# A decoder layer on eight cores: y's sums a slot later, a quarter of the gate product ahead of the loop, one-pass transposes, w1's sum in two columns

### Which function is being tuned?

```python
proj = einsum('blh,eh->bel', x, Win); hs, gate = proj[:, :512], proj[:, 512:]
hs = silu(causal_conv4(hs) + bconv)
dt_in, Bm, Cm = split(einsum('bdl,pd->blp', hs, Wx))       # 128, 16, 16 columns
dt = softplus(dt_in @ Wdt + bdt)
h[t] = exp(A * dt[t]) * h[t-1] + dt[t] * Bm[t] * hs[t]     # 512 channels x 16 states
y = (h @ Cm + hs * D) * silu(gate)
x = layernorm(x + y @ Wout)
x = layernorm(x + x @ softmax(query @ key))                # query, key from ctx
h = silu(bitlinear(x, W1)); x = layernorm(x + bitlinear(h, W2))
# bitlinear: activations rounded to 127 steps of their row's maximum,
# weights to -1, 0, 1 times mean(abs(w))
```

### What was edited?

y is summed one slot later for steps 0 to 11, with steps 11 and 12 both at slot 16; after that the lag is four slots as before. The gate's product is split into quarters (half of the columns, half of the contraction), the first ahead of the loop, the other three at slot 3; bank 5 instead of bank 6 takes dt3 for that. The four products with the identity that add ident or vT into PSUM become transposes. The absolute sum of w1 was made in four columns by VectorE, the last of them in the loop; now VectorE makes one column of three quarters ahead of the loop, and ScalarE a second at slot 6. Some work changes slots: w1's mean from 4 to 6 (TensorE) and 5 to 7 (VectorE), w1's scaling from 9 and 10 to 14 and 15, its signs from 15 and 19 to 17 and 20, w2's first scaling from 22 to 23, C times gate from 22 to 17, wg from 31 to 29, z's first gating from 12 to 14.

```diff
--- before.py
+++ after.py
@@ -63,8 +63,8 @@
     ["proj2", "uT0", "q2T0"],
     ["proj3", "q2T1"],
     ["dt1", "uT2", "y1", "y3"],
-    ["bc", "y0", "y2", "acc0"],
-    ["dt0", "dt3", "gate", "g2T", "energy", "vT", "acc1"],
+    ["bc", "dt3", "y0", "y2", "acc0"],
+    ["dt0", "gate", "g2T", "energy", "vT", "acc1"],
     ["dt2", "uT1", "wsum1", "qk", "wsum2", "zT0", "attT", "zT1", "zT2", "wg", "zT3", "qT", "down"],
 ]
 BANK = {name: bank for bank, names in enumerate(BANK_USES) for name in names}
@@ -81,16 +81,22 @@
 LAG_Y = 4
 SLOTS = range(0, STEPS + LAG_Y)
 
-PE_AT = {"gate": 3, "uT": {3: 1, 8: 2}, "wsum1": 4, "g2T": 9, "qk": 9, "energy": 14, "wsum2": 15, "zT": {19: 0, 25: 1, 28: 2},
-         "add_z": {22: 0, 27: 1, 30: 2}, "attT": 23, "wg": 31, "vG": STEPS + 1, "v": STEPS + 2}
-ACT_AT = {"uT": {4: 1, 12: 2}, "gate": 5, "qk": 12, "ex": 18, "zT": {21: 0, 27: 1, 29: 2}, "g2T": 14, "attT": 25,
-          "w2_abs": {11: 0, 13: 1}, "scale": ({9: 0, 10: 1}, {22: 0}), "sign": {15: 0, 19: 1}}
-POOL_AT = {"ub": {4: 7, 12: 15, 20: 23, 25: 31}, "Cg": 22, "ssum": 19}
-DVE_AT = {"w1_abs": {1: 3}, "u": {4: 2, 5: 3}, "w1_mean": 5, "g2": 6, "z": {12: 0, 20: 1, 27: 2, 31: 3}, "energy": 15,
+
+Y_AT = {s: [s - LAG_Y] for s in SLOTS if s >= LAG_Y}
+Y_AT[LAG_Y] = []
+Y_AT.update({s: [s - LAG_Y - 1] for s in range(LAG_Y + 1, 16)})
+Y_AT[16] = [11, 12]
+
+PE_AT = {"gate": 3, "uT": {3: 1, 8: 2}, "wsum1": 6, "g2T": 9, "qk": 9, "energy": 14, "wsum2": 15, "zT": {19: 0, 25: 1, 28: 2},
+         "add_z": {22: 0, 27: 1, 30: 2}, "attT": 23, "wg": 29, "vG": STEPS + 1, "v": STEPS + 2}
+ACT_AT = {"uT": {4: 1, 12: 2}, "gate": 5, "w1_abs": 6, "qk": 12, "ex": 18, "zT": {21: 0, 27: 1, 29: 2}, "g2T": 14, "attT": 25,
+          "w2_abs": {11: 0, 13: 1}, "scale": ({14: 0, 15: 1}, {23: 0}), "sign": {17: 0, 20: 1}}
+POOL_AT = {"ub": {4: 7, 12: 15, 20: 23, 25: 31}, "Cg": 17, "ssum": 19}
+DVE_AT = {"u": {4: 2, 5: 3}, "g2": 6, "w1_mean": 7, "z": {14: 0, 20: 1, 27: 2, 31: 3}, "energy": 15,
           "w2_mean": 16, "ssum": 18, "vT": STEPS - 1}
 LOW_PAIRS = 1
 HIGH_PAIRS = 7
-ABS_PIECES = (4, 2)
+W1_BY_VECTOR = 3 * HK * F // 4
 PIECES = 2
 
 LATE = 2
@@ -174,7 +180,7 @@
         late = sb("late", [P, M])
         zT = sb("zT", [P, DC, M])
 
-        wsum = sb("wsum", [P, sum(ABS_PIECES)])
+        wsum = sb("wsum", [P, 2 * PIECES])
         wmean = sb("wmean", [P, 2])
         winv = sb("winv", [P, 2])
 
@@ -268,8 +274,8 @@
 
             wait_read(eng, f"dt{c}")
 
-        def piece(tile, i, pieces=PIECES):
-            size = tile.shape[1] // pieces
+        def piece(tile, i):
+            size = tile.shape[1] // PIECES
             return slice(i * size, (i + 1) * size)
 
         def inputs(step):
@@ -339,13 +345,17 @@
                                           stop=(k == HK - 1))
                 mm.then_inc(full(name), 1)
 
-            def gate():
-                pe.wait_ge(ld["wing"], 16)
-                wait_free(pe, "gate")
-                for k in range(HK):
-                    mm = nc.tensor.matmul(bank("gate"), xT[:, k, M:T], wing[:, k, :], start=(k == 0),
-                                          stop=(k == HK - 1))
-                mm.then_inc(full("gate"), 1)
+            def gate(quarter):
+
+                half, k = divmod(quarter, HK)
+                if quarter == 0:
+                    pe.wait_ge(ld["wing"], 16)
+                    wait_free(pe, "gate")
+                columns = slice(half * DI // 2, (half + 1) * DI // 2)
+                mm = nc.tensor.matmul(bank("gate")[:, columns], xT[:, k, M:T], wing[:, k, columns], start=(k == 0),
+                                      stop=(k == HK - 1), skip_group_check=True)
+                if quarter == 2 * HK - 1:
+                    mm.then_inc(full("gate"), 1)
 
             def dt_input(i):
 
@@ -421,8 +431,8 @@
                     for n in range(HK):
                         at = n * H + t * P
                         if n == t:
-                            nc.tensor.matmul(bank("attT")[:, at:at + P], ident[:, :], ident[:, :], start=True, stop=False,
-                                             skip_group_check=True)
+                            nc.tensor.matmul(bank("attT")[:, at:at + P], ident[:, :], ident[:, :], is_transpose=True,
+                                             start=True, stop=False, skip_group_check=True)
                         mm = nc.tensor.matmul(bank("attT")[:, at:at + P], ex[:, t, n * P:(n + 1) * P], diag_srec[:, t, :],
                                               start=(n != t), stop=True, skip_group_check=True)
                 mm.then_inc(full("attT"), 1)
@@ -438,9 +448,8 @@
 
             def sum_weights(i):
 
-                name, lo = f"wsum{i + 1}", i * ABS_PIECES[0]
-                hi = lo + ABS_PIECES[i]
-                pe.wait_ge(wabs_ready[i], ABS_PIECES[i])
+                name, lo, hi = f"wsum{i + 1}", i * PIECES, (i + 1) * PIECES
+                pe.wait_ge(wabs_ready[i], PIECES)
                 wait_free(pe, name)
                 if i == 0:
                     pe.wait_ge(tiles_ready, 1)
@@ -505,8 +514,8 @@
 
                 wait_free(pe, "acc0")
                 for k in range(HK):
-                    nc.tensor.matmul(bank("acc0")[:, k * P:(k + 1) * P], vT[:, k, :], ident[:, :], start=(k == 0), stop=False,
-                                     skip_group_check=True)
+                    nc.tensor.matmul(bank("acc0")[:, k * P:(k + 1) * P], vT[:, k, :], ident[:, :], is_transpose=True,
+                                     start=(k == 0), stop=False, skip_group_check=True)
 
             def z_transpose(c):
                 wait_read(pe, f"y{c}")
@@ -604,20 +613,23 @@
             for c in range(1, DC):
                 dt_proj(c)
             u_transpose(0)
+            gate(0)
             for s in SLOTS:
                 if s in PE_STEPS:
                     input_terms(s)
-                if s % PAIRS == LAG_Y % PAIRS and 0 <= s - LAG_Y < STEPS:
-                    skip_term(s // PAIRS)
-                if 0 <= s - LAG_Y < STEPS - LATE:
-                    sum_y(s - LAG_Y)
+                for step in Y_AT.get(s, []):
+                    if step % PAIRS == 0:
+                        skip_term(step // PAIRS)
+                    if step < STEPS - LATE:
+                        sum_y(step)
                 if s == PE_AT["vG"]:
                     acc_vG()
                 if s == PE_AT["v"]:
                     last_z_transpose()
                     acc_v()
                 if s == PE_AT["gate"]:
-                    gate()
+                    for quarter in range(1, 2 * HK):
+                        gate(quarter)
                 if s in PE_AT["uT"]:
                     u_transpose(PE_AT["uT"][s])
                 if s == PE_AT["qk"]:
@@ -718,13 +730,18 @@
                 nc.scalar.activation(qk[:, 1, :], bank("qk")[:, H:2 * H], ACT.Identity,
                                      bias=vec[:, V_BK:V_BK + 1]).then_inc(read("qk"), 1)
 
+            def abs_w1():
+
+                act.wait_ge(ld["w1"], 16)
+                nc.scalar.activation(w1q[:, :, :].rearrange("p k f -> p (k f)")[:, W1_BY_VECTOR:], w1f[:, W1_BY_VECTOR:],
+                                     ACT.Abs, accum_out=wsum[:, 1:2]).then_inc(wabs_ready[0], 1)
+
             def abs_w2(i):
 
                 if i == 0:
                     act.wait_ge(ld["w2"], 16)
-                at = ABS_PIECES[0] + i
-                part = piece(w2f, i, ABS_PIECES[1])
-                nc.scalar.activation(w2q[:, :, :].rearrange("p k h -> p (k h)")[:, part], w2f[:, part],
+                at = PIECES + i
+                nc.scalar.activation(w2q[:, :, :].rearrange("p k h -> p (k h)")[:, piece(w2f, i)], w2f[:, piece(w2f, i)],
                                      ACT.Abs, accum_out=wsum[:, at:at + 1]).then_inc(wabs_ready[1], 1)
 
             def scale_weights(which, i):
@@ -824,6 +841,8 @@
                     exp_energy()
                 if s == ACT_AT["gate"]:
                     gate_tanh()
+                if s == ACT_AT["w1_abs"]:
+                    abs_w1()
                 if s == ACT_AT["attT"]:
                     read_att()
                 if s in ACT_AT["w2_abs"]:
@@ -1047,10 +1066,9 @@
                     a = nc.vector.tensor_scalar(diag_B[:, half, n, :], ident[:, :], bc[:, half, n:n + 1], None, ALU.mult)
                 a.then_inc(diag_low_ready, 1)
 
-            def abs_w1(i):
-                if i == 0:
-                    dve.wait_ge(ld["w1"], 16)
-                nc.vector.tensor_reduce(wsum[:, i:i + 1], w1f[:, piece(w1f, i, ABS_PIECES[0])], AX.X, ALU.add,
+            def abs_w1():
+                dve.wait_ge(ld["w1"], 16)
+                nc.vector.tensor_reduce(wsum[:, 0:1], w1f[:, 0:W1_BY_VECTOR], AX.X, ALU.add,
                                         apply_absolute_value=True).then_inc(wabs_ready[0], 1)
 
             def dt_times_hs(c):
@@ -1202,8 +1220,7 @@
             first_B_diagonals(1)
             dt_times_hs(1)
             read_uT0()
```

(5 more changed lines are left out.)

### Where does the old version spend its time?

The page is one execution under the profiler, slowest core; times in us unless marked ns, Lnnn a source line. Parts: engine busy times, 40 slices in busy tenths (PEclk is TensorE's granted clock), DMA queues, the critical chain, the costliest instruction groups (busy, mean ns, idle before and its releaser), DMA issues.

```text
span 78.7 us, 1225 instructions; the slowest of 8 cores (76.9 to 78.7 us)
## 1 busy us (share of the span) xinstructions
PE 69.4 (88%) x387; PEld 55.5 (71%) x388; DVE 60.5 (77%) x101; ACT 58.2 (74%) x118; POOL 44.4 (56%) x70
## 2 busy tenths in 40 slices
PE   4999889979999948999999999999999999698700
PEld 4995689858668826888898889987998864243400
DVE  1014881798999999889999999999996848559370
ACT  4258757399979999999999999994361499163730
POOL 3012993079966589958944679999995205010000
PEclk9999999999999999999999999999999999999995
DMA  0779999301588993000000000000000000000001
GB/s 9 233 195 225 240 317 327 143 5 53 59 350 218 374 363 128 0 4 0 0 4 0 8 0 0 0 0 0 0 0 0 0 8 0 0 0 0 0 0 67
DMA packets 3210, 6.56 MB, mean 83 GB/s; under 512 B 498, under 2 KB 1924, under 8 KB 2948
## 3 DMA queue, kind: packets, MB, share of 16 engines
q1 hardware_dynamic: 3060, 6.35, 25.9%
q10 hardware_dynamic: 144, 0.13, 0.5%
HBM read 6.34 MB, written 0.14 MB: 82 GB/s over the span
## 4 chain that ended last, share of the span: by engine, by line
PE 52%; DMA 23%; DVE 12%; SPq 4%; POOL 3%; issue 2%; ACT 2%; DVEq 0%; ACTq 0%
PE bank L467 22%; DMA Bb<-b_rows 13%; DMA wx<-in_wx 8%; PE bank L485 8%; SPq L284 3%; PE bank L356 3%; PE bank L366 2%; DMA c_rows<-bc_rows 2%; PE bank L539 2%; DVE hmax L1155 2%; POOL ub L918 2%; PE bank L549 1%; PE bank L586 1%; PE bank L426 1%; PE bank L436 1%
## 5 line engine op out<-in xcount | busy, mean ns | idle before, releaser
L1097 DVE TENSOR_TENSOR_SCAN h<-decay,bank 128x512 f32<-128x512 f32 x28 | 32.4, 1201 | 1.1 <-PE bank L467 1.0
L467 PE MATMUL bank<-diag_B,uT 128*128 128x256 f32 x112 | 28.6, 382 | 0.5 <-DVE uT L1063 0.5
L758 ACT ACTIVATE decay<-dt,negA 128x255 f32<-128x255 f32 x64 | 27.4, 506 | 0.0
L935 POOL TENSOR_TENSOR hc<-h,Cb 128x256 f32<-128x256 f32 x30 | 23.1, 793 | 6.0 <-DVE h L1097 3.7
L467 PEld LDWEIGHTS bank<-diag_B,uT 128*128 128x128 f32 x112 | 19.3, 190 | 2.4 <-DVE uT L1063 0.8
L485 PE MATMUL bank<-ident,hc 128*128 128x128 f32 x60 | 11.3, 276 | 1.5 <-POOL hc L935 1.4
L485 PEld LDWEIGHTS bank<-ident,hc 128*128 128x128 f32 x60 | 7.8, 141 | 4.6 <-POOL hc L935 2.7
L904 POOL TENSOR_TENSOR diag_B<-ident,bc 128x512 f32<-128x512 f32 x6 | 6.2, 1061 | 3.7 <-DVE diag_B L1047 3.7
L494 PE MATMUL bank<-w1q,identb 128*128 128x512 bf16 x26 | 5.9, 379 | 0.1
L918 POOL TENSOR_TENSOR ub<-u,Bb 128x512 f32<-128x512 f32 x4 | 5.1, 1278 | 1.2 <-DMA Bb<-b_rows 1.2
L1006 DVE SCALAR_TENSOR_TENSOR conv<-bank,vec,conv 128x255 f32<-128x255 f32 (+2 forms) x9 | 4.2, 480 | 2.0 <-ACT conv L665 1.7
(11 more groups left out here) (150 smaller groups left out, 112.6 us busy)
## 6 DMA issues: line engine op xcount, KB each, us to landing
w1f<-in_w SPq DMA_DIRECT2D x1, 1024.0 KB, 8.7
w2f<-in_w SPq DMA_DIRECT2D x1, 1024.0 KB, 11.9
Cb<-c_rows SPq DMA_DIRECT2D x1, 768.0 KB, 7.9
wing<-in_wing SPq DMA_DIRECT2D x1, 512.0 KB, 9.6
win<-in_win SPq DMA_DIRECT2D x3, 128.0 KB, 4.1
woutT<-in_woutT SPq DMA_DIRECT2D x1, 384.0 KB, 10.8
xT<-in_xT SPq DMA_DIRECT2D x1, 256.0 KB, 3.6
wx<-in_wx SPq DMA_DIRECT2D x1, 256.0 KB, 6.5
```

Of the source, the lines that this page charges most:

```text
L467: mm = nc.tensor.matmul(inputs(step).rearrange("p (j t) -> p j t", j=2)[:, :, half * M:(half + 1) * M], uT[:, c, half, :], diag_B[:, half, ...
L758: a = nc.scalar.activation(decay[:, step % DECAY_RING, j, 1:T], dt[:, c, 1:T], ACT.Exp, scale=negA[:, i:i + 1])
L935: nc.gpsimd.tensor_tensor(hc[:, step % HC_RING, :, :], h[:, step % H_RING, :, M:T], factor, ALU.mult).then_inc(hc_ready, 1)
L1097: nc.vector.tensor_tensor_scan(h[:, step % H_RING, :, :].rearrange("p j t -> p (j t)"), decay[:, step % DECAY_RING, :, :].rearrange("p j t ...
```

### What were the times without the change?

| what | value |
|---|---|
| median of three runs | 80.21 us (80.21 to 80.48) |
| profiled execution | 80.54 us, span of its slowest core 78.7 us |
| spans of the eight cores | 76.9 to 78.7 us |
| TensorE busy | 69.4 us, 88% |
| VectorE busy | 60.5 us, 77% |
| ScalarE busy | 58.2 us, 74% |
| GpSimd busy | 44.4 us, 56% |
| 28 scans of 512 elements from PSUM | 32.4 us, 1201 ns each |
| 112 records of input products | 28.6 us |

### What was predicted before the run?

VectorE and TensorE were taken to set the loop's pace together. 1.2 us at the tenth scan plus about 0.5 at the end, less 0.2 for friction, gave 1.5 us saved: 78.7 us, range 78.1 to 79.6.

### Did it help?

About level: a run takes 0.47% more time than it did.

The changed kernel takes 80.97 us (median of 20 runs) against 80.59 us for the kernel before (20 runs, timed beside it). The ratio is 1.0047, interval 1.0028 to 1.0067: slightly slower, where 78.7 us was forecast. The profiled execution took 80.73 us; its slowest core spans 78.9 us (78.7 before).

The account below looks back on a forecast made before the run.

Parts of the forecast that it names:

- a gain of 0.5 us at the end: Loop end: TensorE, ahead and with wg earlier, removes most of VectorE's 0.63 us wait for the last y sum.
- The 0.68 us wait at scan 10: Mid loop: VectorE's wait for an input product, from TensorE standing 1.42 us at step 4's y sum; later y sums avoid it.
- TensorE has no idle time from 30 us on: Loop: TensorE busy from about 30 us to the loop's end, so a saving counts only as far as VectorE and TensorE get it.
- The lead at scan 10: Mid loop: the tenth scan starts about 1.2 us earlier, bound by VectorE.
- The allowance of 0.2 us for friction: Whole sum: 0.2 us subtracted from the gains for new friction.
- TensorE's relief: TensorE loses about 0.43 us of gate product, half of w1's mean (0.95 us) and of four 0.22 us identity products.
- its added 0.75 us: ScalarE takes on about 0.75 us; decays around steps 19 to 21, ready about 2 us early, may cost some gain.
- The forecast's way to the other side: GpSimd still starts C's products at 29.04 us, later decays hold scans around step 21 over 1 us: 80.4 us; no separate chance.

### Why was the prediction wrong?

**The main cause.** The change moves the product wg (G by wnat) on TensorE from slot 31 of the loop to slot 29, and the forecast took this for a help at the end of the loop. It is the cause of the slowdown. Placed at slot 29, it stands ahead of step 30's input product on TensorE, and scan 30 waits 0.73 us for that product on all eight cores of the changed kernel. The kernel before with only this move took 81.45 us, ratio 1.0119 (1.0060 to 1.0178), with 44.89 us instead of 44.23 from the first scan to the first statistics behind the loop. The changed kernel with only this move undone took 80.57 us instead of 80.97, ratio to the kernel before 1.0003 (0.9968 to 1.0038), with a loop of 43.91 us instead of 44.44. The rest of the change is level in time.

The step that failed: the sum counted a gain of 0.5 us at the end, because VectorE's 0.63 us wait for the last y sum would end, and did not ask what the wg product passes on its way forward. The 0.63 us did end. The price was the 0.73 us at scan 30, which comes back to TensorE as a wait of 0.40 us for vT. Nor was the 0.63 us there to be won: in the kernel before TensorE waits for nobody in the last six microseconds ahead of the statistics, on any core, so that its list sets the end, and wg's place does not make that list shorter. In time the two placements differ by 0.4 us in the changed kernel (80.97 against 80.57) and by 1.0 us in the kernel before (81.45 against 80.48 in the same session).

**One wait of one core, counted for the kernel.** The 0.68 us wait at scan 10, with TensorE's 1.42 us behind it, stood in the trace of the slowest core. On the seven others the same profiled execution shows no such VectorE wait, and of TensorE at that y sum at most 0.57 us. They ended at 76.9 to 78.0 us of span against that core's 78.7, so removing the wait could bring the slowest core's time down by 0.7 us at most. That TensorE has no idle time from 30 us on also held for that core alone; the others stood 0.1 to 0.9 us there. The mechanism was right: with y's sums back at four slots, three of eight cores wait 0.67 us at scan 10, and the kernel takes 81.27 us. None of the 40 cores in the five executions with the later sums has that wait. But this is a matter of when the rows of B and C land.

**The lead at scan 10, and that it lasts.** The forecast had scan 10 start 1.2 us earlier. Counted from the first scan it started 0.73 us earlier in the mean of the cores (13.31 against 14.04 us), because seven of them had no wait to lose. What VectorE was relieved of did arrive: with wg put back, undoing w1's part moved scan 7 from 9.74 to 10.43 us. But these 0.69 us are 0.34 at scan 23 and 0.14 at the statistics. The allowance of 0.2 us for friction was the mis-sized term. Of the 0.55 us lost between scan 7 and vT, scans 7 and 23 account for 0.29: they take their input from SBUF and collide with GpSimd's products (for scan 7 on core 7 of the changed kernel 1.60 us instead of 1.19). Another 0.18 us are VectorE's waits, most of them for ScalarE's sums of the exponentials, 0.06 to 0.49 us on five cores. The rest is spread over many rows.

**TensorE's relief.** The forecast put TensorE some 1.8 us ahead. With wg put back, it stands still longer instead: its waits of over 0.06 us from the first scan to the statistics come to 1.42 us in the mean of the cores, against 0.81 in the kernel before. Of this, 0.23 us stand on every core ahead of the last output product, for which ScalarE has yet to copy z: the 0.22 us that the two transposes of v save just ahead of it end there. The rest are waits for rows of GpSimd and ScalarE in mid loop.

**ScalarE.** The worry that its added 0.75 us would hold the decays back was not borne out: no scan waits for a decay, though the closest now comes 0.1 us ahead of its scan. Leaving its absolute sum out shortened the loop by 0.09 us, and reading g2T ahead of w1's scaling, which ended a wait of TensorE of 0.4 to 1.0 us on seven of eight cores, left the loop at 44.46 us. The forecast's way to the other side, 80.4 us because GpSimd starts no sooner and ScalarE's decays come late, came nearest to the time, with the wrong mechanism. And the forecast started from 80.21 us, the median of three runs, where twenty gave 80.59; 0.4 us of its distance is that.

**What stays open.** With wg put back, the loop is 0.32 us shorter than the kernel before's, yet the time is the same. Over all their runs in that session the mean span of the eight cores is shorter, 77.84 against 78.09 us (medians), but that of the slowest core is not, 78.75 against 78.70, and the slowest core sets the time. Why the slowest core gets nothing is not known. In the profiled executions the first scan also started later, 19.09 against 18.79 us in the mean. Neither the gate's quarter nor w1's sum does that: on all 64 cores of the eight profiled executions the first scan starts 5.62 us behind VectorE's copy of dtin, and both pieces of work come after that copy. Up to there the lists are the same, so the scatter of the loads is the likely reason, which was not tested.

### What carries over to other kernels?

Before moving a filler product forward in an in-order engine's list, name the instructions that it passes and ask whose input they make: 0.87 us put ahead of a just-in-time product cost 0.73 us of the engine that waited for it. A wait is a gain only on the engine that sets the end; VectorE's 0.63 us stood beside a TensorE that had no idle time in that stretch. On a kernel of several cores read a wait on all of them before counting it, since the slowest core may own the only copy, and its gain ends where the next core stands. And a lead won early in a loop of four coupled engines must be followed to the end, milestone by milestone, before it is put in the sum.

### What did the runs show of the hardware that was not expected?

A scan with both inputs in SBUF and GpSimd's product exclude each other in time, and the traces show by how much. The eight traces hold 256 such scans. 190 of them started while a product of GpSimd had more than 0.14 us left to run, and each took that remainder plus 1.08 us (1.075 to 1.086). For example, scan 7 took 1.60 us with 0.52 us left, the last scan 1.46 with 0.37, and scan 23 took 1.76 with 0.68. With at most 0.14 us left or none, a scan took 1.19 to 1.23 us, but for two of 66, which took 1.81 and 1.83. In the other direction, a product of GpSimd that starts within such a scan, usually 0.73 us long, ends 0.52 to 0.53 us behind the scan's end and takes up to 1.71 us. By the same sum scan 23 took 1.74 to 1.76 us on all eight cores of the kernel before and 1.39 to 1.40 us on five of them after; what differed was how much of GpSimd's product was left. Scans that read PSUM stay between 1.18 and 1.22 us in all eight traces.
